# Scan layer: skip term in front of a projection, decays signalled in two parts, the first dx ahead of its step, GpSimd's inflow in front of its product

## The chip, the core and the metric

The kernel runs on one core of a Trainium2 chip. A core has a matrix engine (TensorE, PE in the rows; its weight loads are PEld), three elementwise engines (VectorE, DVE; ScalarE, ACT; GpSimd, POOL), and SyncE (SP), which here issues all DMA transfers. Each engine works through its own queue of instructions in order, and engines meet only at semaphores. The metric is the device time of one execution in microseconds; the engines' records of one execution are the profile.

## The reference

Two layers over an image tensor of 16 x 64 x 64 x 96. Layer 0 is a filtered convolution block and a quantized two-layer perceptron, layer 1 a Mamba block (a selective scan) and another perceptron, each with a normalization before it and a residual add behind. The part that matters here is the Mamba block:

```python
xz = einsum('blc,ec->ble', u, W_in);  xs, z = split(xz, 2)
xc = silu(sum(xp[:, k:k + L, :] * conv_w[:, k] for k in range(3)) + conv_b)
dbc = einsum('bld,ed->ble', xc, W_x)          # gives dt (6), B (16), C (16)
delta = softplus(einsum('blr,dr->bld', dt, W_dt) + b_dt)
dA = exp(delta[..., None] * A)                 # A = -exp(A_log), 16 states
dBu = delta[..., None] * B[:, :, None, :] * xc[..., None]
h = dA_t * h + dBu_t;  y = einsum('bdn,bn->bd', h, C_t)     # scan over the tokens
y = (y + xc * D) * silu(z)
out = einsum('bld,cd->blc', y, W_out)
```

`d_inner` is 192, the sequence of an image has 4096 tokens, and there are 16 images.

## The kernel before, in words

The four blocks run one after another. The Mamba block (`mamba_layer`) takes two images at a time in chunks of T = 512 tokens: 8 pairs of images with 8 chunks each, 64 chunks in all, numbered n. The 192 channels are three blocks j = 0, 1, 2 of 64. In the projections the 128 partitions hold a block of both images; in the scan they hold a block of one image for two of its 16 states. Two images with 16 states each thus give N = 16 steps i to a chunk (even ones for the first image, odd ones for the second), and each step has three scans, one for each block.

What happens in a step i of chunk n:

- ScalarE copies the row of B into PSUM (`copy_b`, L1440, for step i + 2) and computes the three decays exp(delta * A) of step i + 1 into three PSUM banks (`decay_of`, L1451). The banks are single, so each decay waits for the scan that reads the bank before it. The semaphore `decay_ready` counts one up when the third is done.
- VectorE makes the inflow (delta * xc) * B of step i + 1 for blocks 0 and 1 (`inflow_of`, L1295), and then runs the three scans of step i (`scan`, L1311).
- GpSimd saves the last column of the new states as the carry (L1597), waits for it, multiplies the states in place by the row of C (L1602, `part_ready`), and makes the inflow of block 2 for step i + 2 (L1581, `inflow_2_ready`).
- TensorE adds up the states of two steps (a pair) in three PSUM banks (`accumulate`, L1691), every second step. There are 8 state buffers.
- SyncE loads the rows of B and C, 4 buffers each.

Between these stands the preparation of chunk n + 1, given by the step at which each engine does each part. TensorE: projections into xc and the gate (`project_in`) in steps 0 to 3, the projection of dt, B and C (`project_dbc`, L1656, by w_x) and the skip term xc * D of chunk n (`skip`, L1684) in step 5, the three v = W_dt dt (`project_v`, L1665) in steps 5, 6 and 7, and `sum_delta` (L1676), four matmuls that add the terms of the softplus, in steps 9, 10 and 11. ScalarE: `silu_of_xc` and `silu_of_gate` (L1400, L1403) with a change of its function table before and after, `to_dbc` (L1408), two reads of each v (`to_v`, L1414 and L1415), exponentials and logarithms of the softplus (`to_e`, `to_log`, `to_back`, L1419 to L1430), and in steps 10 to 12 the copy of each finished delta out of PSUM (`to_delta`, L1434), each in front of the decays of the next step. VectorE multiplies it by xc in the same steps, between the second and the third scan (`to_dx`, L1316). All parts use one PSUM bank, bank 7, so a part must be read before the next is written: the second `sum_delta` waits for `to_delta` and `to_dx` of the first. SyncE spreads delta and dx to the partitions of the scan (`spread_out`, L1197, four transfers for each j) in steps 10 to 12.

The previous chunk is finished in the same loop: `to_gated` (L1322) in step 3, `project_out` (L1699) and `to_result` (L1327) in step 4; `skip` overwrites the banks of `project_out` and so waits for `to_result`.

A step of the queue never overtakes: what stands behind a waiting instruction on the same engine waits too. The bodies of the engines' loops are written out by hand for the 16 steps; the first chunk and the last two are outside the loop.

## Time and profile before

| | |
|---|---|
| median of 3 runs | 9658.5 us (9658.06 to 9674.27) |
| the profiled execution | 9656.46 us, its span 9654.6 us |
| busy share | TensorE 79%, VectorE 80%, ScalarE 64%, GpSimd 64% |
| scans (L1311) | 3072, 3733.9 us busy, 340.4 us idle before them, 339.5 for ScalarE's decays |
| products with C (L1602) | 1024, 3525.1 us, 3442 ns each |
| decays (L1451) | 3072, 1972.2 us, 709.2 us idle before them |
| a chunk in the loop, from one start of the statistics on VectorE to the next | 92.54 and 95.20 us in turn |
| around the skip in the chunk of rows 2 | the last projection matmul ends at 5008.44, the result adds of VectorE at 5009.22 |
| last 655 us | second perceptron and the end of the scan |

The Mamba block runs from about 2,950 to about 9,100 us of the span. A line of the page's list of groups has the line of the kernel, the engine, the operation, what is written and read, the count, the busy time and the mean of one, and then the idle time of the engine just before these instructions with what ended it. Such idle time costs the kernel something only where that engine is the one for which the others wait. The timeline has the single instructions in order of time; several in a row of one kind are merged, with their count.

### The profile page before, as it was taken

To read this page: it belongs to the slowest core of one execution; us is meant where nothing else is said; L and a number is where in the kernel's file an instruction comes from. 1 tells how busy PE (TensorE), PEld (TensorE's weight loads), DVE (VectorE), ACT (ScalarE), POOL (GpSimd) and SP (SyncE) were. 2 spreads that over 40 slices of the span, in tenths; PEclk is the share of its full clock that TensorE was granted. 3 is DMA by queue.
4 is the path that set the end of the run, shared out by engine and by line. 5 is a ranking of instruction groups with operands and counts; after the bars stand their busy time and mean duration, and the time that the engine had idled before them with its cause. 6 is when DMAs were issued, how large, how long until landed. Compare 5 with 4: busy or idle time off the path is not lost. (4 is left out here: it accounts for less than half of the span.)

```text
span 9654.6 us, 161394 instructions
## 1 busy us (share of the span) xinstructions
PE 7598.1 (79%) x38534; PEld 3976.5 (41%) x38534; DVE 7692.3 (80%) x10371; ACT 6139.3 (64%) x10118; POOL 6212.5 (64%) x5957
## 2 busy tenths in 40 slices
PE   7999999999665777777777777777777777777666
PEld 5777777777442232323223232322323232232244
DVE  4555555554895888888888888888888888888899
ACT  3544444444675766766666676666667666666577
POOL 0111101111684888888888888888888888888788
PEclk9999999999766888888888888888888888888776
DMA  2120221201232444444444444444444444444332
GB/s 38 37 40 14 40 40 27 40 14 26 84 97 80 134 128 138 125 139 129 134 136 128 138 125 139 129 134 136 128 138 125 139 129 134 136 128 136 100 96 93
DMA packets 759614, 977.48 MB, mean 101 GB/s; under 512 B 295737, under 2 KB 394810, under 8 KB 759450
## 3 DMA queue, kind: packets, MB, share of 16 engines
q1 hardware_dynamic: 759450, 975.39, 36.2%
q8 instruction: 91, 1.49, 0.1%
q14 instruction: 73, 0.60, 0.0%
HBM read 664.61 MB, written 109.05 MB: 80 GB/s over the span
## 5 line engine op out<-in xcount | busy, mean ns | idle before, releaser
L1311 DVE TENSOR_TENSOR_SCAN mamba_state<-mamba_ps,mamba_carry,mamba_inflow 128x512 f32<-128x512 f32 x3072 | 3733.9, 1266 | 340.4 <-ACT mamba_ps L1451 339.5
L1602 POOL TENSOR_TENSOR mamba_state<-mamba_state,mamba_c_all 128x1536 f32<-128x1536 f32 x1024 | 3525.1, 3442 | 188.1 <-POOL mamba_carry L1597 188.1
L1451 ACT ACTIVATE mamba_ps<-mamba_spread,mamba_a_neg 128x512 f32 (+1 forms) x3072 | 1972.2, 682 | 709.2 <-DVE mamba_state L1311 701.5
L1691 PE MATMUL mamba_ps<-mamba_state,mamba_fold 128*64 128x512 f32 x6144 | 1630.4, 630 | 102.3 <-POOL mamba_state L1602 102.0
L482 POOL COPY conv_staged<-conv_wide 64x240 f32 x640 | 286.9, 448 | 2108.7 <-PE conv_ps L506 1709.8
L1295 DVE TENSOR_TENSOR mamba_inflow<-mamba_spread,mamba_ps 128x1024 f32<-128x1024 f32 x1024 | 1250.3, 1221 | 156.8 <-DVE mamba_state L1311 50.0
L1581 POOL TENSOR_TENSOR mamba_inflow<-mamba_spread,mamba_b_all 128x512 f32<-128x512 f32 x1024 | 1303.2, 1273 | 2.3 <-DMA mamba_spread<-mamba_raw 2.3
L1645 PE MATMUL mamba_ps<-mamba_u_t,mamba_w_taps 96*64 96x512 f32 x2304 | 887.2, 736 | 302.2 <-ACT mamba_u_t L1387 213.2
L408 ACT ACTIVATE conv_slope<-conv_ps,conv_coef 128x500 f32<-128x500 f32 x960 | 730.7, 768 | 573.6 <-PE conv_ps L515 527.2
L283 DVE TENSOR_TENSOR conv_poly<-conv_ps,conv_slope 128x500 f32<-128x500 f32 x960 | 647.7, 678 | 536.8 <-ACT conv_slope L408 534.9
L1691 PEld LDWEIGHTS mamba_ps<-mamba_state,mamba_fold 128*64 128x64 f32 x6144 | 483.7, 144 | 1160.7 <-issue 897.5
L523 PEld LDWEIGHTS conv_ps<-conv_w_t,conv_poly 128*100 128x100 f32 x9600 | 884.0, 168 | 91.2 <-issue 77.0
L523 PE MATMUL conv_ps<-conv_w_t,conv_poly 128*100 128x96 f32 x9600 | 907.9, 253 | 0.0
L515 PE MATMUL conv_ps<-conv_fine,conv_w_t 97*128 97x500 f32 x1920 | 871.0, 590 | 18.4 <-DVE conv_fine L279 18.4
L1676 PE MATMUL mamba_ps<-mamba_raw,mamba_ident 128*128 128x512 f32 x768 | 516.1, 761 | 290.1 <-DVE mamba_raw L1316 286.4
L1597 POOL TENSOR_TENSOR mamba_carry<-mamba_state,mamba_ones 128x3 f32<-128x3 f32 x1024 | 201.6, 197 | 731.7 <-DVE mamba_state L1311 725.3
L1440 ACT COPY mamba_ps<-mamba_b_all 128x512 f32<-128x512 f32 x1024 | 613.1, 599 | 46.1 <-DVE mamba_inflow L1295 45.6
L1645 PEld LDWEIGHTS mamba_ps<-mamba_u_t,mamba_w_taps 96*64 96x64 f32 x2304 | 267.3, 164 | 771.6 <-issue 569.8
L830 ACT CAST mlp_h<-mlp_ps 128x512 f16<-128x512 f32 x768 | 423.3, 590 | 214.1 <-PE mlp_ps L931 212.9
L925 PE MATMUL mlp_ps<-mlp_ident,mlp_normed 128*96 128x128 f32 x1024 | 224.2, 359 | 394.6 <-DVE mlp_normed L782 386.0
L1656 PE MATMUL mamba_ps<-mamba_xc,mamba_w_x 128*76 (+1 forms) x384 | 308.3, 968 | 247.7 <-ACT mamba_xc L1400 247.7
L515 PEld LDWEIGHTS conv_ps<-conv_fine,conv_w_t 97*128 97x128 f32 x1920 | 341.0, 191 | 323.3 <-issue 320.5
(128 smaller groups left out, 11027.4 us busy)
## 6 DMA issues: line engine op xcount, KB each, us to landing
mamba_b_all<-bc_rows SPq DMA_DIRECT2D x2048, 128.0 KB, 2.8
mamba_c_all<-bc_rows SPq DMA_DIRECT2D x2048, 128.0 KB, 2.8
mamba_spread<-mamba_raw SPq DMA_DIRECT2D x768, 256.0 KB, 4.0
mlp_tok<-x SPq DMA_DIRECT2D x256, 192.0 KB, 2.4
conv_raw<-in_x SPq DMA_DIRECT2D x16, 1536.0 KB, 15.6
conv_image<-in_x SPq DMA_DIRECT2D x32, 768.0 KB, 9.1
x<-conv_image SPq DMA_DIRECT2D x32, 768.0 KB, 7.4
x<-mlp_result SPq DMA_DIRECT2D x128, 192.0 KB, 1.9
```

Of the source, the lines that this page charges most:

```text
L283: v.tensor_tensor(poly[:, odd, j, :], ps[:, 2 + j, 0:GN], slope[:, j, :], ALU.mult).then_inc(emptied[2 + j], 1)
L408: s_.activation(slope[:, j, :], ps[:, 2 + j, 0:GN], ACT.Identity, bias=coef[:, j, 1:2], scale=coef[:, j, 2:3]).then_inc(slope_ready, 1)
L515: t.matmul(ps[:, 2 + j, 0:GN], w1_t[:, j * 128:(j + 1) * 128], fine[:, odd, :], start=True, stop=True).then_inc(filled[2 + j], 1)
L523: ins = t.matmul(ps[0:GRID, 5 + odd, g * C:(g + 1) * C], poly[:, odd, j, g * GRID:(g + 1) * GRID], w2_t[:, j, :], start=j == 0, stop=j == ...
L1295: v.tensor_tensor(inflow[:, i % 2, 0:DVE_J, :], spread_of(n, i % 2, 1)[:, 0:DVE_J, :], ps[:, B_BANK, :].unsqueeze(1).to_broadcast([128, DV ...
L1311: v.tensor_tensor_scan(state[:, i % STATES, j, :], ps[:, DECAY_BANK + j, :], inflow[:, i % 2, j, :], start, ALU.mult, ALU.add).then_inc(st ...
L1440: s_.copy(ps[:, B_BANK, :], b_all[:, i % C_SLOTS, :]).then_inc(b_copied, 1)
L1451: ins = s_.activation(ps[:, DECAY_BANK + j, :], spread_of(n, i % 2, 0)[:, j, :], ACT.Exp, scale=a_neg[:, j, i // 2:i // 2 + 1])
L1581: g_.tensor_tensor(inflow[:, i % 2, DVE_J:JB, :].rearrange("p j t -> p (j t)"), spread_of(n, i % 2, 1)[:, DVE_J, :], b_all[:, i % C_SLOTS, :],
L1602: g_.tensor_tensor(state[:, i % STATES, :, :], state[:, i % STATES, :, :], c_all[:, i % C_SLOTS, :].unsqueeze(1).to_broadcast([128, JB, T] ...
L1645: ins = t.matmul(ps[rows, BANK_7, :], w_taps[:, tap, j * 64:(j + 1) * 64], u_t[:, b, tap:tap + T], start=tap == 0, stop=tap == TAPS - 1)
L1691: ins = t.matmul(ps[64 * b:64 * b + 64, j, :], fold[:], state[:, (pair * 2 + b) % STATES, j, :], start=False, stop=pair == N // 2 - 1)
```

## The change

Five edits, all in the Mamba block's loops.

On TensorE, `skip(n)` stands in front of `project_dbc(n + 1)` in step 5, and in step 6 the second `project_v` in front of the sum of pair 1. On ScalarE, `decay_of` now counts `decay_ready` up after the decays of block 1 and of block 2, so twice in a step; VectorE's first two scans wait for the first signal and the third scan for the second. The first `to_delta` moves on ScalarE from step 10 to step 9, still in front of the decays (now those of step 10), and the first `to_dx` on VectorE from between the scans of step 10 to ahead of them. On GpSimd the inflow for step i + 2 stands between the carry and the product with C, no longer behind the product. The move of `silu_of_gate` under another condition changes nothing in its order.

```diff
@@ scan (VectorE)
-                dve.wait_ge(decay_ready, u + 1)
+                dve.wait_ge(decay_ready, u * 2 + 1)
...
-                        if i in (10, 11, 12) and prepare:
+                        if i in (11, 12) and prepare:
                             to_dx(n + 1, i - 10)
                         dve.wait_ge(inflow_2_ready, u + 1)
+                        dve.wait_ge(decay_ready, u * 2 + 2)
@@ body (VectorE)
+                    if i == 10 and not last:
+                        to_dx(n + 1, 0)
                     scan(n, i, not last)
@@ decay_of (ScalarE)
-                ins.then_inc(decay_ready, 1)
+                    if j > 0:
+                        ins.then_inc(decay_ready, 1)
@@ body (ScalarE)
-                    if i == 5 and not last:
-                        silu_of_gate(n + 1)
-                    if i in (10, 11, 12) and not last:
-                        to_delta(n + 1, i - 10)
+                        if i == 5:
+                            silu_of_gate(n + 1)
+                        if i in (9, 11, 12):
+                            to_delta(n + 1, max(i - 10, 0))
@@ body (GpSimd)
+                    if i < N - 2:
+                        inflow_of(n, i + 2)
+                    elif not last:
+                        inflow_of(n + 1, i + 2 - N)
                     pool.wait_ge(carry_saved, u + 1)
...
                                      ALU.mult).then_inc(part_ready, 1)
-                    if i < N - 2:
-                        inflow_of(n, i + 2)
-                    elif not last:
-                        inflow_of(n + 1, i + 2 - N)
@@ body (TensorE)
                     if i == 5:
+                        skip(n)
                         if not last:
                             project_dbc(n + 1)
-                        skip(n)
                         accumulate(n, 0)
...
                     if i == 6:
-                        accumulate(n, 1)
                         if not last:
                             project_v(n + 1, 1)
+                        accumulate(n, 1)
```

TensorE's queue in steps 5 to 8 of the first chunk, before (`mamba_w_x` is `project_dbc`, `mamba_d_diag` the skip, `mamba_fold` a pair sum of six matmuls, `mamba_w_dt` a v):

```order
L1656 MATMUL mamba_ps<-mamba_xc,mamba_w_x 76x512 x3
L1684 MATMUL mamba_ps<-mamba_xc,mamba_d_diag 128x512 x3
L1691 MATMUL mamba_ps<-mamba_state,mamba_fold 64x512 x6
L1665 MATMUL mamba_ps<-mamba_dbc,mamba_w_dt 128x512
L1691 MATMUL mamba_ps<-mamba_state,mamba_fold 64x512 x6
L1665 MATMUL mamba_ps<-mamba_dbc,mamba_w_dt 128x512 x2
L1691 MATMUL mamba_ps<-mamba_state,mamba_fold 64x512 x12
```

and of the change:

```order
L1688 MATMUL mamba_ps<-mamba_xc,mamba_d_diag 128x512 x3
L1660 MATMUL mamba_ps<-mamba_xc,mamba_w_x 76x512 x3
L1695 MATMUL mamba_ps<-mamba_state,mamba_fold 64x512 x6
L1669 MATMUL mamba_ps<-mamba_dbc,mamba_w_dt 128x512 x2
L1695 MATMUL mamba_ps<-mamba_state,mamba_fold 64x512 x6
L1669 MATMUL mamba_ps<-mamba_dbc,mamba_w_dt 128x512
L1695 MATMUL mamba_ps<-mamba_state,mamba_fold 64x512 x12
```

The skip has moved ahead of the w_x product, and the second v ahead of the second pair sum.

ScalarE's queue from the decays of step 9 to those of step 11 of the first chunk, before (`mamba_ps<-mamba_spread` are decays, `mamba_raw<-mamba_ps` a delta copied, `mamba_logs` and `mamba_back` terms of the softplus):

```order
L1424 ACTIVATE mamba_logs<-mamba_raw 128x1024
L1425 ACTIVATE mamba_back<-mamba_raw 128x1024
L1451 ACTIVATE mamba_ps<-mamba_spread,mamba_a_neg 128x512 x3
L1430 ACTIVATE mamba_back<-mamba_back 128x1024
L1365 ACTIVATE mamba_log_var<-mamba_var_eps 128x8
L1367 ACTIVATE mamba_guess<-mamba_log_var 128x8
L1440 COPY mamba_ps<-mamba_b_all 128x512
L1434 COPY mamba_raw<-mamba_ps 128x512
L1451 ACTIVATE mamba_ps<-mamba_spread,mamba_a_neg 128x512 x3
```

and of the change:

```order
L1427 ACTIVATE mamba_logs<-mamba_raw 128x1024
L1428 ACTIVATE mamba_back<-mamba_raw 128x1024
L1437 COPY mamba_raw<-mamba_ps 128x512
L1454 ACTIVATE mamba_ps<-mamba_spread,mamba_a_neg 128x512 x3
L1433 ACTIVATE mamba_back<-mamba_back 128x1024
L1368 ACTIVATE mamba_log_var<-mamba_var_eps 128x8
L1370 ACTIVATE mamba_guess<-mamba_log_var 128x8
L1443 COPY mamba_ps<-mamba_b_all 128x512
L1454 ACTIVATE mamba_ps<-mamba_spread,mamba_a_neg 128x512 x3
```

The first delta now stands ahead of the decays of step 10 and of the last term, and not behind them.

VectorE's queue at steps 9 to 11 of the first chunk, of the change (the scans are listed as SCALAR_TENSOR_TENSOR; `mamba_raw<-mamba_ps,mamba_xc` is a dx):

```order
L1312 SCALAR_TENSOR_TENSOR mamba_state<-mamba_ps,mamba_carry,mamba_inflow 128x512 x3
L1295 TENSOR_TENSOR mamba_inflow<-mamba_spread,mamba_ps 128x1024
L1317 TENSOR_TENSOR mamba_raw<-mamba_ps,mamba_xc 128x512
L1312 SCALAR_TENSOR_TENSOR mamba_state<-mamba_ps,mamba_carry,mamba_inflow 128x512 x3
L1295 TENSOR_TENSOR mamba_inflow<-mamba_spread,mamba_ps 128x1024
```

The first dx stood between the second and the third scan of step 10 and now stands ahead of the first.

## Rows read from the trace of the kernel before

**Rows 1.** Waits of VectorE, 3,500 to 9,000 us: waits for whom: total us, times, longest
```profile
DVE mamba_state L1311 <- ACT mamba_ps L1451: 313.2, 148, 5.4
DVE mamba_raw L1316 <- ACT mamba_raw L1434: 183.2, 118, 2.7
```

**Rows 2.** Timeline of VectorE, one chunk: start us, us, engine, line, operation, count, [idle before]
```profile
5017.28 3.63 DVE L1311 TENSOR_TENSOR_SCAN mamba_state<-mamba_ps,mamba_carry,mamba_inflow 128x512 f32<-128x512 f32 x3
...
5021.04 1.22 DVE L1295 TENSOR_TENSOR mamba_inflow<-mamba_spread,mamba_ps 128x1024 f32<-128x1024 f32 x1
...
5026.11 3.63 DVE L1311 TENSOR_TENSOR_SCAN mamba_state<-mamba_ps,mamba_carry,mamba_inflow 128x512 f32<-128x512 f32 x3 [3.85 <-ACT mamba_ps L1451]
...
5031.01 3.63 DVE L1311 TENSOR_TENSOR_SCAN mamba_state<-mamba_ps,mamba_carry,mamba_inflow 128x512 f32<-128x512 f32 x3
...
5041.41 2.46 DVE L1311 TENSOR_TENSOR_SCAN mamba_state<-mamba_ps,mamba_carry,mamba_inflow 128x512 f32<-128x512 f32 x2 [0.53 <-ACT mamba_ps L1451]
...
5051.36 0.69 DVE L1316 TENSOR_TENSOR mamba_raw<-mamba_ps,mamba_xc 128x512 f32<-128x512 f32 x1 [1.97 <-ACT mamba_raw L1434]
...
5060.87 3.63 DVE L1311 TENSOR_TENSOR_SCAN mamba_state<-mamba_ps,mamba_carry,mamba_inflow 128x512 f32<-128x512 f32 x3
```

**Rows 3.** Timeline of VectorE, the next chunk, step 7
```profile
5120.18 3.63 DVE L1311 TENSOR_TENSOR_SCAN mamba_state<-mamba_ps,mamba_carry,mamba_inflow 128x512 f32<-128x512 f32 x3 [5.37 <-ACT mamba_ps L1451]
```

**Rows 4.** Timeline of ScalarE, the chunk of rows 2
```profile
5017.03 0.57 ACT L1408 COPY mamba_dbc<-mamba_ps 76x512 f32<-76x512 f32 x1
...
5022.85 0.69 ACT L1414 ACTIVATE mamba_raw<-mamba_ps,mamba_b_dt 128x512 f32<-128x512 f32 x1 [4.76 <-PE mamba_ps L1665]
...
5024.00 1.91 ACT L1451 ACTIVATE mamba_ps<-mamba_spread,mamba_a_neg 128x512 f32 x3
...
5039.93 1.28 ACT L1451 ACTIVATE mamba_ps<-mamba_spread,mamba_a_neg 128x512 f32 x2
...
5041.15 1.04 ACT L1430 ACTIVATE mamba_back<-mamba_back 128x1024 f32<-128x1024 f32 x1
...
5050.64 0.59 ACT L1434 COPY mamba_raw<-mamba_ps 128x512 f32<-128x512 f32 x1 [2.99 <-PE mamba_ps L1676]
...
5051.12 1.31 ACT L1451 ACTIVATE mamba_ps<-mamba_spread,mamba_a_neg 128x512 f32 x2
```

**Rows 5.** Timeline of TensorE, the same chunk
```profile
5012.25 4.21 PE L1656 MATMUL mamba_ps<-mamba_xc,mamba_w_x 128*76 x6 [3.81 <-ACT mamba_xc L1400]
...
5016.29 2.74 PE L1684 MATMUL mamba_ps<-mamba_xc,mamba_d_diag 128*128 x6
...
5021.69 1.12 PE L1665 MATMUL mamba_ps<-mamba_dbc,mamba_w_dt 12*128 12x512 f32 x2
...
5029.15 4.29 PE L1691 MATMUL mamba_ps<-mamba_state,mamba_fold 128*64 128x512 f32 x12
...
5033.70 2.79 PE L1691 MATMUL mamba_ps<-mamba_state,mamba_fold 128*64 128x512 f32 x12 [0.27 <-POOL mamba_state L1602]
...
5036.43 1.13 PE L1676 MATMUL mamba_ps<-mamba_raw,mamba_ident 128*128 128x512 f32 x2
...
5039.11 1.02 PE L1676 MATMUL mamba_ps<-mamba_back,mamba_ident 128*128 128x512 f32 x2
...
5044.63 2.05 PE L1676 MATMUL mamba_ps<-mamba_raw,mamba_ident 128*128 128x512 f32 x2 [4.50 <-DVE mamba_raw L1316]
```

**Rows 6.** Busy time by stretch: us, busy of each engine, granted clock, DMA
```profile
5011.70:5015.10 3.40, 2.85 (x4) 1.05 (x5) 3.27 (x3) 3.38 (x4) 2.80 (x4) 0.50 0.30 70
```

**Rows 7.** Timeline of GpSimd, the same chunk, step 7
```profile
5029.82 0.20 POOL L1597 TENSOR_TENSOR mamba_carry<-mamba_state,mamba_ones 128x3 f32<-128x3 f32 x1 [3.77 <-DVE mamba_state L1311]
...
5030.19 3.45 POOL L1602 TENSOR_TENSOR mamba_state<-mamba_state,mamba_c_all 128x1536 f32<-128x1536 f32 x1 [0.18 <-POOL mamba_carry L1597]
...
5033.60 1.28 POOL L1581 TENSOR_TENSOR mamba_inflow<-mamba_spread,mamba_b_all 128x512 f32<-128x512 f32 x1
```

**Rows 8.** DMA issues of SyncE, the same chunk, last spread
```profile
5062.25 3.38 SPq L1197 DMA_DIRECT2D mamba_spread<-mamba_raw  x4
```

## The prediction, as it was made before the changed kernel ran

> **What bounds the kernel now.** I read the page's busy table and its costliest groups first, then the waits of VectorE, then the timelines of the four compute engines over one chunk of the scan layer. A chunk is 512 tokens of two images; 64 of them take the layer, and each has 16 steps. I write T7 for the moment at which the scans of step 7 start; all times inside a chunk are those of one chunk near 5,000 us, with the leading 50 left off (T7 = 26.11).
>
> A step on VectorE is one inflow product and three scans, and takes 4.90 us where nothing waits (26.11 to 31.01, [rows 2]). Over 5,500 us VectorE waits 313 us for ScalarE's decays and 183 us for its deltas [rows 1]. All other work of the layer runs beside VectorE, so what counts is which of these two waits gets shorter. In the chunk shown, VectorE stands still 3.85 us ahead of T7; in the next one it is 5.37 us [rows 2, 3]. Chunks come in these two kinds in turn. After T7 there are waits at T10 (0.53 us), at the second dx (1.97) [rows 2] and smaller ones.
>
> Why T7 is late can be followed backward. Decays of step 7 start at 24.00 on ScalarE, behind the two reads of the first v (start 22.85, after 4.76 us of idling for TensorE) [rows 4]. TensorE made that v at 21.69, since the product with w_x (12.25, 4.21 us), the skip term (16.29, 2.74) and the sum of pair 0 stood ahead [rows 5]. Yet ScalarE's copy of dbc, which v needs, began at 17.03 [rows 4]. The w_x product started after 3.81 us in which TensorE waited for xc [rows 5], and it ran at the lower clock: the granted clock of 11.7 to 15.1 was 0.50 of 2.4 GHz [rows 6].
>
> **The change, part by part.**
>
> *Skip ahead of w_x.* The skip needs only xc of the current chunk and the result adds of the previous one, which end about 0.9 us after the last projection matmul; so it fits into the 3.81 us of waiting. It takes 2.74 us at the upper clock [rows 5], from about 9.3 to 12.05, just when xc is there (12.2). TensorE has then hardly idled, so I let w_x run at the upper clock, 6 matmuls like the skip's 6, 2.7 us: end 14.8. The sum of pair 0 takes 2.8 us (one stands in [rows 5]): 17.6. The copy of dbc is on ScalarE, not moved, 17.03 to 17.60 [rows 4]. v starts at 17.7 instead of 21.69, four us earlier. Its matmul to ScalarE's read is 1.16 us (21.69 to 22.85): 18.86. Reads take 1.15 (22.85 to 24.00): decays of step 7 start at 20.0, the first two end at 21.3 (1.31 us, [rows 4]). VectorE wants them at 21.04 + 1.14 = 22.18 [rows 2]. So T7 falls from 26.11 to 22.2, and the whole wait goes; in the other kind of chunk likewise (5.37). Mean: 4.61 us per chunk. What is late next has 0.9 us to spare.
>
> *Decays signalled in two parts.* Worth one decay, 0.6 us, of slack ahead of the first scan. At T7 that is cover, not gain. At T10 the 0.53 us wait would vanish, but the next edit decides T10.
>
> *GpSimd's inflow ahead of the product with C.* The product of step 7 now starts behind the inflow. Before: carry at T7 + 3.71, product + 4.08, end + 7.53 [rows 2, 7]. Now the inflow's 1.28 us comes in, and the 0.18 us for the carry is covered by it: end T7 + 8.7, about 1.15 later. GpSimd's own step falls from about 5.0 us to about 4.8, under VectorE's 4.90; no VectorE wait in the rows is GpSimd's, so I cost this gain at nothing. The inflow of the next chunk's step 0 now comes at T14 + 3.9 and needs the last spread: SyncE issues that at T13 + 1.4 and takes 3.4 us for it (62.25, [rows 8]), done 4.0 us before it is asked for. If it lands a microsecond late, that delays only a product, for which nobody on VectorE waits within several steps.
>
> *First delta and dx ahead of their step.* The first delta (ScalarE) now stands ahead of the decays of step 10, and the first dx (VectorE) ahead of the scans. The delta waits for TensorE's four-term sum, and that for the sum of pair 3, which waits for the product of step 7. Chain from T7: 8.75; pair sum 2.73 (33.70 to 36.43); terms 3.72 (36.43 to 40.13) [rows 5]: delta at T7 + 15.25. Delta to decays 0.48, two decays 1.31, to the scan 0.2 (39.93 + 1.28 against 41.41, [rows 2, 4]): T10 = T7 + 17.2. The first dx, 0.72 us behind its delta, is over by then. Before, T10 was T7 + 15.30. So this edit with the one above costs 1.9 us here. It gives it back at the second dx: there TensorE no longer waits for the first dx (before at 44.63, T7 + 18.5) but for ScalarE's second `back`, which stands behind the decays of step 10 and one 1.04 us instruction [rows 4]: T7 + 18.7. So the four terms start where they did, take the 6.0 us they did (44.63 to 50.64, at the lower clock, [rows 4, 5]), and the second dx comes at T7 + 25.4 against 25.25 before. From there on the queues are as they were: T13 is T7 + 35.05 against 34.76 (60.87 - 26.11). Cost of both edits: 0.3 us per chunk, with its ends in the rivals: a gain of 1.5 if the terms keep the upper clock, a cost of about 4 if everything on TensorE's path loses it. I take 0.3, since the rows that it comes from are the terms' own.
>
> *Late TensorE behind the v's.* With the second v now ahead of the sum of pair 1, both wait for ScalarE's first reads. That pair sum took 2.79 us or 4.29 us [rows 5] by the clock. At 4.29 the third v, the logarithms and the decays of step 9 come some 0.3 us past the 0.9 us of slack; I add 0.3 us.
>
> Sum: 4.61 - 0.3 - 0.3 = 4.0 us for each of the 63 chunks that prepare another: 252 us. The profiled execution took 9656.5 us (span 9654.6), the median of the runs is 9658.5: **9405 us**.
>
> The Trainium skill, "TensorE: Matmul & The Clock Gate", section "HAM oscillation — how this bites in real kernels", says that a TensorE whose bursts are parted by waits falls to half clock again and again and pays it at the start of each burst. The trace agrees at w_x: 4.21 us and a clock of 0.50 after 3.81 us of idling. By it the moved skip saves more than its place, and by it also the new pauses ahead of the sum of pair 3 speak against the change.
>
> **The rivals.**
> 1. *The lower clock moves into the new chain (26%).* TensorE now has pauses between the v's and, waiting for the later product of step 7, about 1.5 to 3 us ahead of the sum of pair 3. Pair sum and terms (6.45 us) stand on the path to T10. For it: a pause of 1.36 us was enough for 4.29 instead of 2.79 us. Against it: a pair sum at the lower clock ends later and closes the next pause; before, just that happened, and the sum of pair 3 ran in 2.79 us. Price: 1.5 us (one pair sum) or more: 2.5 us left per chunk, 158 us, 9500.
> 2. *The terms of the second delta run at the upper clock (10%).* Their pause is now 3.5 us instead of 4.50 [rows 5]. They would take 3.72 instead of 6.0 us, and no dx behind the first would be waited for: T13 is then T10 and three steps and two dx of 0.69 us, T7 + 17.2 + 14.7 + 1.4 = 33.3 instead of 35.05. Gain 5.8 us per chunk, 365 us, 9295.
> 3. *The gain is used up (5%).* If both the pair sum and the terms ran wholly at the lower clock, T10 would come 1.5 to 2.8 plus 2.3 us later: about what T7 gave. 9650.
> 4. *Slower (7%).* The skip itself stands at the lower clock and now ahead of w_x. Skip 5.1 us and w_x 5.4, from 9.3 on, end at 19.8 instead of 16.3; the pair sum 4.3: 24.1; v starts at 24.1, 2.4 us later than before. The split signal gives 0.6 back, so T7 is 1.8 us later than before, and 0.3 more behind it, 130 us, 9790. It decides from a clock lost by about 9.3; against it speaks that the projection has just kept TensorE busy for 6 us.
>
> That the change doesn't do what it says I can exclude: each of the moved instructions stands where it is meant to.
>
> **How the numbers follow.** Own forecast 52% (9340 to 9465), rivals 26, 10, 5 and 7%. A measurement of this kernel tells about 0.2%, 19 us, from no change. Faster: 52 + 26 + 10 = 88%; within: rival 3, 4%, its remaining 1% to slower: 8%. Range: down towards rival 2 and through most of rival 1 (2.4 us lost per chunk): 9320 to 9560.
>
> **What would show it.** Right: no wait, or under 0.5 us, ahead of the scans of step 7; w_x in about 2.7 us with no long pause before it; T10 at T7 + 17, with VectorE waiting some 1 us for the first delta ahead of the first dx and then for the decays; the second dx at T7 + 25.4; chunks of about 90 us where they were 92.5 and 95.2. Wrong: T10 past T7 + 19 with pair 3's sum over 3 us (rival 1), terms of the second delta under 4.5 us (rival 2), or w_x over 4 us (rival 4). The waits of VectorE should fall from 496 us to about 260 per 5,500 us.

## The result, and the profile after

The changed kernel takes 9292.2 us (median of 4 runs, 9284.1 to 9297.2) against 9660.9 us of the kernel before beside it: a ratio of 0.9616 (95% interval 0.9602 to 0.9631), 369 us less. The forecast was 9405 us with a range of 9320 to 9560: the direction was right, but the gain came out at 369 us instead of 252 and the time lies below the range.

The busy table of the page of after, engine by engine (busy us, share of the span of 9282.1 us, instructions):

```profile
PE 7442.2 (80%) x38534; PEld 3914.6 (42%) x38534; DVE 7686.4 (83%) x10371; ACT 6145.0 (66%) x10118; POOL 6197.5 (67%) x5957
```

VectorE still sets the pace; it does the same work in a shorter span. The gain lies in what it waits for. VectorE's waits over 5,200 us inside the scan layer (3,500 to 8,700; line waited at, releaser, us in total, times, longest), first of the kernel before:

```profile
DVE mamba_state L1311 <- ACT mamba_ps L1451: 295.1, 138, 5.4
DVE mamba_raw L1316 <- ACT mamba_raw L1434: 170.4, 110, 2.7
```

and of after:

```profile
DVE mamba_raw L1317 <- ACT mamba_raw L1437: 102.9, 134, 1.3
DVE mamba_state L1312 <- ACT mamba_ps L1454: 48.5, 88, 1.3
```

The wait for decays has shrunk from 295 to 49 us, and that for deltas from 170 to 103 us. Together they are 151 us instead of 466 over these 5,200 us, where the forecast had 496 fall to about 260 over 5,500 us.

Two groups of TensorE over the same stretch show where TensorE ran more often at the upper clock. Lines of TensorE's matmuls (shape, count, then busy us, mean ns, and idle time before them), of before:

```profile
L1656 PE MATMUL mamba_ps<-mamba_xc,mamba_w_x 128*76 x336 | 268.9, 966 | 213.5 <-ACT mamba_xc L1400 213.5
...
L1676 PE MATMUL mamba_ps<-mamba_logs,mamba_ident 128*128 128x512 f32 x332 | 218.7, 748 | 0.0
```

and of after:

```profile
L1680 PE MATMUL mamba_ps<-mamba_logs,mamba_ident 128*128 128x512 f32 x354 | 212.6, 687 | 0.0
...
L1660 PE MATMUL mamba_ps<-mamba_xc,mamba_w_x 128*76 (+1 forms) x348 | 160.4, 597 | 0.0
```

A w_x matmul takes 597 ns instead of 966, and it no longer waits for xc. A matmul of this part of a delta's terms takes 687 ns instead of 748: more of them now run at the upper clock.

The chain that the prediction followed can be read in one chunk of after, with T7 (start of the scans of step 7) at 5082.12. TensorE's timeline (start, us, work, idle time before it and releaser):

```profile
5069.57 2.84 PE L1688 MATMUL mamba_ps<-mamba_xc,mamba_d_diag 128*128 x6 [1.05 <-DVE mamba_tok L1328]
5072.25 2.74 PE L1660 MATMUL mamba_ps<-mamba_xc,mamba_w_x 128*76 x6
...
5077.64 1.12 PE L1669 MATMUL mamba_ps<-mamba_dbc,mamba_w_dt 12*128 12x512 f32 x2
...
5100.62 1.13 PE L1680 MATMUL mamba_ps<-mamba_raw,mamba_ident 128*128 128x512 f32 x2 [3.46 <-ACT mamba_back L1433]
...
5103.30 1.02 PE L1680 MATMUL mamba_ps<-mamba_back,mamba_ident 128*128 128x512 f32 x2
```

The skip and w_x stand back to back at the upper clock (2.84 and 2.74 us), where w_x took 4.21 us [rows 5]. VectorE's timeline of that chunk, scans of steps 6 and 7, then the first dx, the scans of step 10, the second dx and the scans of step 13:

```profile
5077.25 3.60 DVE L1312 TENSOR_TENSOR_SCAN mamba_state<-mamba_ps,mamba_carry,mamba_inflow 128x512 f32<-128x512 f32 x3
...
5082.12 3.62 DVE L1312 TENSOR_TENSOR_SCAN mamba_state<-mamba_ps,mamba_carry,mamba_inflow 128x512 f32<-128x512 f32 x3
...
5097.98 0.69 DVE L1317 TENSOR_TENSOR mamba_raw<-mamba_ps,mamba_xc 128x512 f32<-128x512 f32 x1 [1.11 <-ACT mamba_raw L1437]
5099.12 3.63 DVE L1312 TENSOR_TENSOR_SCAN mamba_state<-mamba_ps,mamba_carry,mamba_inflow 128x512 f32<-128x512 f32 x3 [0.45 <-ACT mamba_ps L1454]
...
5106.39 0.66 DVE L1317 TENSOR_TENSOR mamba_raw<-mamba_ps,mamba_xc 128x512 f32<-128x512 f32 x1
...
5115.00 3.62 DVE L1312 TENSOR_TENSOR_SCAN mamba_state<-mamba_ps,mamba_carry,mamba_inflow 128x512 f32<-128x512 f32 x3
```

Step 7 follows step 6 after 4.87 us without a wait; before, 3.85 us of waiting stood there, 5.37 in the other kind of chunk [rows 2, 3]. T10 is T7 + 17.0, and the second dx comes at T7 + 24.27 with no wait at all, where it had waited 1.97 us [rows 2]. TensorE's rows show why: after a pause of 3.46 us the four terms of the second delta went from 5100.62 to 5104.32, in 3.7 us. Yet in another chunk, after the same pause, they took 5.4 us:

```profile
5012.53 1.12 PE L1680 MATMUL mamba_ps<-mamba_raw,mamba_ident 128*128 128x512 f32 x2 [3.47 <-ACT mamba_back L1433]
5013.49 1.76 PE L1680 MATMUL mamba_ps<-mamba_logs,mamba_ident 128*128 128x512 f32 x2
5015.04 1.91 PE L1680 MATMUL mamba_ps<-mamba_raw,mamba_ident 128*128 128x512 f32 x2
5016.75 1.18 PE L1680 MATMUL mamba_ps<-mamba_back,mamba_ident 128*128 128x512 f32 x2
```

The busy time by stretch has the granted clock of both (length, busy PE, PEld, DVE, ACT, POOL, then the clock, DMA share, GB/s):

```profile
5100.60:5104.30 3.70, 3.68 (x10) 1.49 (x10) 3.57 (x4) 2.89 (x7) 2.70 (x10) 1.00 0.36 108
5012.50:5018.00 5.50, 5.47 (x10) 2.17 (x12) 5.37 (x5) 3.36 (x8) 4.50 (x10) 0.69 0.54 153
```

A clock of 1.00 is 2.4 GHz throughout; 0.69 says that 1.2 GHz was granted for most of the stretch.

After has four kinds of chunk, which follow each other in the order 88.64, 88.20, 88.10, 86.63 us (twice the first of them is left out), where before had two in turn. From the timelines (us; T7 − T6 is the distance of two steps' scans, the others are distances from T7):

| kernel | chunk length | T7 − T6 | T10 | second terms: start, length | T13 |
|---|---|---|---|---|---|
| before | 92.54 / 95.20 | 8.83 / 10.36 | 15.3 | 18.52, 6.0 / 6.7 | 34.76 / 35.51 |
| after, 1 chunk in 4 | 86.63 | 4.87 | 17.0 | 18.5, 3.7 | 32.88 |
| after, 1 in 4 | 88.64 | 5.85 | 17.0 | 18.5, 5.1 | 33.89 |
| after, 1 in 4 | 88.20 | 4.87 | 17.3 | 18.8, 5.4 | 34.45 |
| after, 1 in 4 | 88.10 | 4.87 | 17.0 | 18.5, 5.4 | 34.16 |

The mean chunk went from 93.87 to 87.89 us: 5.98 us, times 63 chunks 377 us, of which the runs show 369. Of the 5.98, step 7 gave 4.48 (a mean T7 − T6 of 5.11 instead of 9.60), the stretch from T7 to T13 gave 1.29 (33.84 instead of 35.13), and 0.21 lies elsewhere in the chunk.

### The profile page after: what moved, and what is told of

Read it like the earlier page. It is cut to its first block and busy times, and to the rows that moved or that the text cites. A ratio compares the mean times of both kernels' runs of the same rounds, so it can differ in the third digit from the quotient of the medians.

```text
span 9282.1 us, 163333 instructions
## 1 busy us (share of the span) xinstructions
PE 7442.2 (80%) x38534; PEld 3914.6 (42%) x38534; DVE 7686.4 (83%) x10371; ACT 6145.0 (66%) x10118; POOL 6197.5 (67%) x5957
## 5 line engine op out<-in xcount | busy, mean ns | idle before, releaser
L1695 PE MATMUL mamba_ps<-mamba_state,mamba_fold 128*64 128x512 f32 x6144 | 1669.7, 646 | 182.6 <-POOL mamba_state L1610 182.6
L1649 PE MATMUL mamba_ps<-mamba_u_t,mamba_w_taps 96*64 96x512 f32 x2304 | 863.7, 717 | 301.7 <-ACT mamba_u_t L1390 212.7
L1680 PE MATMUL mamba_ps<-mamba_raw,mamba_ident 128*128 128x512 f32 x768 | 458.3, 681 | 228.1 <-ACT mamba_back L1433 222.0
L1633 PE MATMUL mamba_ps<-mamba_ident,mamba_normed 128*96 128x128 f32 x512 | 111.5, 357 | 362.3 <-ACT mamba_u_t L1390 320.7
```

The costliest lines, as they stand in the source:

```text
L1649: ins = t.matmul(ps[rows, BANK_7, :], w_taps[:, tap, j * 64:(j + 1) * 64], u_t[:, b, tap:tap + T], start=tap == 0, stop=tap == TAPS - 1)
L1695: ins = t.matmul(ps[64 * b:64 * b + 64, j, :], fold[:], state[:, (pair * 2 + b) % STATES, j, :], start=False, stop=pair == N // 2 - 1)
```

## The experiments

Each edit is against the kernel before or the changed one, as said. All ratios are to the kernel before, run beside them.

### 1. The skip term alone

```diff
 (kernel before, TensorE)
                     if i == 5:
+                        skip(n)
                         if not last:
                             project_dbc(n + 1)
-                        skip(n)
```

> The kernel before with only the skip moved ahead of the w_x product. My theory (the wait ahead of step 7 is the skip and the slow w_x product in front of the first v): that wait goes, 4.6 us per chunk, and the second delta's terms still stand at the lower clock behind a pause of 4.5 us, so about 290 us: 9370. Rival (the split signal or another edit was needed for it): over 9450.

Measured: 9338.2 us, ratio 0.9667 (0.9651 to 0.9683). The kernel before took 9657.8 us beside it, so this one move of an instruction group gives 320 of the 369 us; the theory held, and the time is 32 us under the 9370 that I expected. Every chunk is 88.75 us long, T7 − T6 is 4.90 with no wait, and T13 is T7 + 34.85, near what it was before. The other edits together bring about 46 us.

### 2. The skip term behind w_x again, all else as changed

```diff
 (changed kernel, TensorE)
                     if i == 5:
-                        skip(n)
                         if not last:
                             project_dbc(n + 1)
+                        skip(n)
```

> The changed kernel with the skip behind the w_x product again. Theory: the split signal takes 0.6 us off the wait ahead of step 7 and the rest of it comes back, 3.3 and 4.8 us, 9540 to 9560. Rival (the other edits carry a large part of the gain by themselves): under 9450.

Measured: 9550.1 us, ratio 0.9883 (0.9867 to 0.9900). The wait ahead of step 7 is back: 4.36 us in each chunk. The group of w_x over the same 5,200 us:

```profile
L1660 PE MATMUL mamba_ps<-mamba_xc,mamba_w_x 128*76 x342 | 302.7, 1057 | 240.0 <-ACT mamba_xc L1403 240.0
```

With the idle time back ahead of it, a w_x matmul takes 1057 ns. So the skip's place is worth 258 us with the other edits there, and 320 us alone. The parts don't add up. At step 7 the move alone takes T7 − T6 from 9.60 to 4.90; with the other edits there it goes from 9.31 to a mean of 5.11. And T13 comes 0.28 us earlier by the move alone, but only 0.11 (33.95 to 33.84) with the others there.

### 3. Is it the place or the clock? The skip twice

The skip is computed once ahead of w_x and thrown away, and once more where it stood before, so that w_x finds a busy TensorE but nothing is saved behind it.

```diff
 (kernel before, TensorE)
                     if i == 5:
+                        wait_past(pe, gated_ready, n)
+                        pe.wait_ge(result_ready, n * 2 + SEED)
+                        settle(pe)
+                        for j in range(JB):
+                            t.matmul(ps[:, j, :], d_diag[:, j, :], slot_of(xc, n)[:, j, :], start=True, stop=True)
                         if not last:
                             project_dbc(n + 1)
                         skip(n)
```

> The kernel before with a second copy of the skip's matmuls ahead of the w_x product, the true skip staying behind it. It parts clock from order: w_x then runs at the upper clock, but the skip still stands between it and the first v. Theory: w_x 2.7 us instead of 4.2 to 5.4, the first v starts 3.1 us behind the start of step 6's scans instead of 4.4 and 5.9, and T7 - T6 is 7.5 us instead of 8.8 and 10.4: about 2.3 us per chunk, 9510. Rival (the order alone matters): 9658.

Measured: 9549.9 us, ratio 0.9884 (0.9867 to 0.9900). The gain of 109 us is clear of the noise, but smaller than I expected. TensorE's timeline of a chunk:

```profile
5070.78 2.84 PE L1740 MATMUL mamba_ps<-mamba_xc,mamba_d_diag 128*128 x6 [1.11 <-DVE mamba_tok L1327]
5073.47 2.79 PE L1656 MATMUL mamba_ps<-mamba_xc,mamba_w_x 128*76 x6
5076.10 2.74 PE L1684 MATMUL mamba_ps<-mamba_xc,mamba_d_diag 128*128 x6
...
5081.49 1.12 PE L1665 MATMUL mamba_ps<-mamba_dbc,mamba_w_dt 12*128 12x512 f32 x2
```

The extra work in front took no time from w_x; it made it faster: 2.79 us instead of 4.21. T7 − T6 is 7.41 in every chunk, where it was 9.60 in the mean and is 4.90 with the skip moved. So of the 4.70 us that the move gives at step 7, 2.19 come from the clock and the start of w_x, and 2.51 from the 2.74 us of the skip that no longer stand behind it. The second dx still waits 2.66 us here, and its terms run at the lower clock in every chunk (6.7 us), so that T13 is T7 + 35.45 instead of a mean of 35.13, which takes part of the gain back.

The Trainium skill, "TensorE: Matmul & The Clock Gate", section "HAM oscillation — how this bites in real kernels", warns that bursts parted by waits fall to half the clock; filling the wait is the reverse of that, and 966 against 602 ns for a w_x matmul agrees:

```profile
L1656 PE MATMUL mamba_ps<-mamba_xc,mamba_w_x 128*76 x342 | 159.3, 602 | 0.0
```

Not every such wait cost the clock here: the second delta's terms of the changed kernel kept the upper clock behind 3.46 us in one chunk of four.

### 4. GpSimd's product first again

```diff
 (changed kernel, GpSimd)
-                    if i < N - 2:
-                        inflow_of(n, i + 2)
-                    elif not last:
-                        inflow_of(n + 1, i + 2 - N)
                     pool.wait_ge(carry_saved, u + 1)
...
                                      ALU.mult).then_inc(part_ready, 1)
+                    if i < N - 2:
+                        inflow_of(n, i + 2)
+                    elif not last:
+                        inflow_of(n + 1, i + 2 - N)
```

> The changed kernel with GpSimd's inflow behind the product again. Theory: the product of step 7 ends 1.15 us earlier, and it stands on the path to T10 (product, pair sum, four terms, first delta, decays): T10 comes at T7 + 15.9 instead of 17.0, 1.1 us per chunk, 9220. Rival (GpSimd's shorter step gives more than the late product takes): 9292 or slower.

Measured: 9313.3 us, ratio 0.9643 (0.9627 to 0.9659), 21 us slower than the changed kernel. (The two intervals just touch, 0.9627 against 0.9631, but the four times, 9309.6 to 9318.8, all lie above the changed kernel's 9284.1 to 9297.2.) My theory missed, sign and all. The chain did move as I had it: in 51 of the loop's last 58 chunks T10 fell from T7 + 17.0 to 16.12, and the terms of the second delta start at T7 + 17.62 instead of 18.5. But in 44 of them they then end later:

```profile
5111.69 2.07 PE L1680 MATMUL mamba_ps<-mamba_raw,mamba_ident 128*128 128x512 f32 x2 [3.47 <-ACT mamba_back L1433]
5113.56 1.91 PE L1680 MATMUL mamba_ps<-mamba_logs,mamba_ident 128*128 128x512 f32 x2
...
5116.97 1.49 PE L1680 MATMUL mamba_ps<-mamba_back,mamba_ident 128*128 128x512 f32 x2
```

6.8 us from the first to the last, nearly all at the lower clock, after a pause of the same 3.47 us. T13 is T7 + 34.66 in such a chunk; the mean is 34.37, against 33.84 in the changed kernel. A chain that starts 0.9 us earlier ends 0.5 us later in the mean, since its last burst runs at the lower clock. It isn't so in every chunk: in 7 of the 58 the terms took 5.1 us, and T13 was T7 + 32.9. Against the 0.5 us stands 0.2 at step 7: here no chunk waits there.

### 5. Delta and dx inside their step again

```diff
 (changed kernel; VectorE, then ScalarE)
-                        if i in (11, 12) and prepare:
+                        if i in (10, 11, 12) and prepare:
                             to_dx(n + 1, i - 10)
...
-                    if i == 10 and not last:
-                        to_dx(n + 1, 0)
...
-                        if i in (9, 11, 12):
-                            to_delta(n + 1, max(i - 10, 0))
+                        if i in (10, 11, 12):
+                            to_delta(n + 1, i - 10)
```

> The changed kernel with the first delta and first dx back in step 10. Theory: T10 then does not wait for the first delta and comes at T7 + 15, the first dx finds its delta, and the second terms start at T7 + 18.4 about as now. If they run at the upper clock, T13 comes 1.5 us earlier per chunk, 9200; if the later start costs the clock in all chunks, 9370. Rival (the move of the dx is where the unforeseen part of the gain comes from): 9400, that is, 110 us slower than the changed kernel.

Measured: 9252.2 us, ratio 0.9577 (0.9561 to 0.9593): 40 us faster than the changed kernel. This part of the change costs time. Of the two cases that I had named for the second terms, upper and lower clock, both came. T10 falls to T7 + 14.68, with no wait. VectorE's first and second dx in one chunk:

```profile
5093.58 0.69 DVE L1317 TENSOR_TENSOR mamba_raw<-mamba_ps,mamba_xc 128x512 f32<-128x512 f32 x1 [0.55 <-ACT mamba_raw L1435]
...
5100.55 0.69 DVE L1317 TENSOR_TENSOR mamba_raw<-mamba_ps,mamba_xc 128x512 f32<-128x512 f32 x1 [1.37 <-ACT mamba_raw L1435]
```

The first dx waits 0.55 us; in the changed kernel it waits 1.11 and the scans behind it 0.45 more. In every second chunk the second dx waits 1.37 us, its terms at the lower clock (5.4 us); in the others they take 3.7 us, the second dx doesn't wait, and T13 is T7 + 32.45. Six chunks of the 62, one in every ten, are longer still, 91.0 us.

### 6. One signal for the decays

```diff
 (changed kernel; VectorE, then ScalarE)
-                dve.wait_ge(decay_ready, u * 2 + 1)
+                dve.wait_ge(decay_ready, u + 1)
...
-                        dve.wait_ge(decay_ready, u * 2 + 2)
...
-                    if j > 0:
-                        ins.then_inc(decay_ready, 1)
+                ins.then_inc(decay_ready, 1)
```

> The changed kernel with one signal after the third decay. Theory: T10 waits for a third decay, 0.6 us more in each chunk, and step 7 keeps little slack: 40 to 60 us slower, 9330 to 9350. Rival (the split is cover only, without a price): 9292.

Measured: 9339.3 us, ratio 0.9670 (0.9653 to 0.9686), 47 us slower than the changed kernel, as expected. T10 is 17.66 instead of 17.0, which is the 0.6 us of one decay. Chunks are 89.32 and 88.17 us in turn. What the split signal is worth without the move of the delta was not run.

### 7. Keep the clock up in the pause ahead of the second delta

Three matmuls with weights of zero add nothing to sums that are being formed, and fill TensorE's pause of 3.46 us (`zeros` is a tile of 128x128, cleared once at the start).

```diff
 (changed kernel, TensorE)
+            def fill(n, count):
+                for k in range(count):
+                    t.matmul(ps[:, k % JB, :], zeros[:], slot_of(xc, n)[:, k % JB, :], start=False, stop=False)
...
+                    if i == 10 and not last:
+                        pe.wait_ge(delta_ready, (n + 1) * JB + 1)
+                        fill(n, 3)
                     if i in (9, 10, 11) and not last:
                         sum_delta(n + 1, i - 9)
```

> The changed kernel with three matmuls more on TensorE per chunk, zero weights added into the banks of the sum, in the pause between the first and the second delta's terms. Theory (what I priced wrongly is the clock of the second terms, and a part of the chunks still pays it): the terms take 3.7 us in every chunk, T13 is T7 + 32.9 in all of them, 1.3 us less on average, 9210. Rival (the length of these terms has nothing to do with TensorE's pause, or more matmuls only cost time): 9290 or more.

Measured: 9231.5 us, ratio 0.9558 (0.9542 to 0.9574): 61 us faster than the changed kernel, with more work. The starts are those of the changed kernel (T10 at 17.0, terms at 18.5), but the terms end at T7 + 22.2 and T13 is T7 + 32.88 in all chunks of the loop behind the first two. The changed kernel's mean of 33.84 less 32.88 is 0.96. The mean chunk went from 87.89 to 87.06, 0.83 less, times 63 is 52 us: the clock in these terms explains most of the gain. The group of the first of them over 5,200 us, changed kernel and then this one:

```profile
L1680 PE MATMUL mamba_ps<-mamba_raw,mamba_ident 128*128 128x512 f32 x708 | 420.4, 678 | 207.3 <-ACT mamba_back L1433 204.4 <-DVE mamba_raw L1317 1.8
```

```profile
L1682 PE MATMUL mamba_ps<-mamba_raw,mamba_ident 128*128 128x512 f32 x708 | 378.3, 616 | 8.9 <-DVE mamba_raw L1319 8.3
```

678 ns fell to 616, and the 204 us of idling for `back` are gone.

### 8. The first delta's terms ahead of pair 3

The sum of pair 3 (2.8 us) stands on the path to T10, waiting for GpSimd; the terms don't need it.

```diff
 (changed kernel, TensorE)
+                    if i == 9 and not last:
+                        sum_delta(n + 1, 0)
                     if i in (9, 11, 13):
                         accumulate(n, (i - 3) // 2)
-                    if i in (9, 10, 11) and not last:
+                    if i in (10, 11) and not last:
                         sum_delta(n + 1, i - 9)
```

> The changed kernel with the first delta's four terms ahead of the sum of pair 3 on TensorE. Theory: the terms no longer wait for GpSimd's product of step 7 and end near T7 + 13.7, T10 is T7 + 15.7, and the sum of pair 3 then fills the pause ahead of the second terms, so these keep the upper clock: T13 at T7 + 31.8, 2.0 us less per chunk, 9140 to 9170. Rival (the pause only moves and the clock is lost elsewhere): 9250 to 9290.

Measured: 9267.5 us, ratio 0.9589 (0.9573 to 0.9605), only 25 us faster than the changed kernel: the rival's time, and the intervals of the two touch. In about one chunk of three it went as I meant: T10 at T7 + 15.72, T13 at T7 + 31.61, a chunk of 85.4 to 85.8 us. TensorE has a pause of 2.6 to 2.7 us ahead of the first terms in all of them. In the other two of three, 88.6 us long, the terms behind it run at the lower clock:

```profile
5014.19 1.51 PE L1680 MATMUL mamba_ps<-mamba_raw,mamba_ident 128*128 128x512 f32 x2 [2.62 <-ACT mamba_back L1433]
5015.50 1.92 PE L1680 MATMUL mamba_ps<-mamba_logs,mamba_ident 128*128 128x512 f32 x2
...
5018.56 1.02 PE L1680 MATMUL mamba_ps<-mamba_back,mamba_ident 128*128 128x512 f32 x2
```

They take 5.4 us, and VectorE pays at the first dx, 2.06 us here and 2.39 in the third kind of chunk:

```profile
5020.41 0.69 DVE L1317 TENSOR_TENSOR mamba_raw<-mamba_ps,mamba_xc 128x512 f32<-128x512 f32 x1 [2.06 <-ACT mamba_raw L1437]
```

### 9. The same with the pause filled

```diff
 (kernel of experiment 8, TensorE)
                     if i == 9 and not last:
+                        fill(n, 3)
                         sum_delta(n + 1, 0)
```

> The kernel of e8 (first terms ahead of the sum of pair 3) with three matmuls of zero weights in the pause ahead of the first terms. Theory: in e8 every second chunk had these terms at the lower clock behind a pause of 2.6 us (85.5 and 88.6 us in turn); with the pause filled all chunks take 85.5 us, 2.4 less than the changed kernel's mean of 87.9, 9140. Rival (the clock falls elsewhere, at the v's): 9200 or more.

Measured: 9152.9 us, ratio 0.9476 (0.9460 to 0.9491): 139 us faster than the changed kernel, and 115 us faster than experiment 8, by three matmuls of zeros. TensorE in one chunk, from the filler on:

```profile
4960.10 2.84 PE L1695 MATMUL mamba_ps<-mamba_xc,mamba_zeros 128*128 x6
4962.88 1.12 PE L1682 MATMUL mamba_ps<-mamba_raw,mamba_ident 128*128 128x512 f32 x2
...
4966.51 2.79 PE L1701 MATMUL mamba_ps<-mamba_state,mamba_fold 128*64 128x512 f32 x12
4970.05 1.12 PE L1682 MATMUL mamba_ps<-mamba_raw,mamba_ident 128*128 128x512 f32 x2 [0.74 <-ACT mamba_back L1435]
```

The time is 13 us above what I expected. All of these rows are at the upper clock, and the sum of pair 3 now stands in what was the next pause: 0.74 us is left of it. VectorE's wait at the dx over 5,200 us is

```profile
DVE mamba_raw L1319 <- ACT mamba_raw L1439: 4.5, 10, 0.7
```

where the changed kernel has 102.9. T13 is T7 + 31.6 in 49 of the loop's last 58 chunks; 7 of the others have the wait of 0.90 us ahead of step 7 that the changed kernel has too.

### 10. A filler between the v's as well

```diff
 (kernel of experiment 9, TensorE)
                     if i == 6:
                         if not last:
+                            fill(n, 1)
                             project_v(n + 1, 1)
```

> As e9, and one matmul of zero weights between the first and the second v. Theory: the sum of pair 1 (4.5 us in the changed kernel) gets the upper clock too, but nothing on VectorE waits for it; 0 to 15 us less than e9, 9130. Rival (the pause at the v's is what still costs in e9): 50 us less than e9.

Measured: 9148.8 us (9146.7 to 9164.4), ratio 0.9476 (0.9460 to 0.9491). This is the lowest median, 1.5% under the changed kernel, but it can't be told from experiment 9. The mean granted clock of the profiled runs rose from 0.898 to 0.907, and the sum of pair 1, behind the filler, takes 2.79 us in more than half of the chunks, where the changed kernel has 4.3 to 5.4. But VectorE gains nothing by it: already in experiment 9 it waited ahead of step 9 in only 2 of 58 chunks.

### 11. Delta inside its step, and filled

```diff
 (kernel of experiment 5, TensorE)
+                    if i == 10 and not last:
+                        fill(n, 4)
                     if i in (9, 10, 11) and not last:
                         sum_delta(n + 1, i - 9)
```

> The kernel of e3 (first delta and dx in step 10) with four matmuls of zero weights ahead of the second terms. Theory: e3 had 86.2 and 88.0 us in turn, the longer ones by second terms at the lower clock; now all take 86.2, 9190. Rival: 9250, as e3.

(`fill` is that of experiment 7.) Measured: 9220.7 us, ratio 0.9548 (0.9532 to 0.9564), 31 us faster than experiment 5 and 31 us slower than I expected. The terms now take 3.7 us in all chunks. But 27 of the loop's last 58 chunks are some 87.8 us long instead of 86.21. In 23 of them the wait ahead of step 7 is 0.90 us and T10 comes at T7 + 15.22 instead of 14.68; all 23, and no other, have the skip at the lower clock (4.53 us). It is the wait that one chunk in four of the changed kernel has too. In the other 4, T10 comes at T7 + 16.2.

### 12. Pair 1's sum ahead of the second v again

```diff
 (changed kernel, TensorE)
                     if i == 6:
+                        accumulate(n, 1)
                         if not last:
                             project_v(n + 1, 1)
-                        accumulate(n, 1)
```

> The changed kernel with the sum of pair 1 ahead of the second v again. My prediction charged 0.3 us per chunk for this edit. Theory: the sum fills the pause between the v's, runs at the upper clock and ends 21.5 us into the chunk where the second v then starts 1.4 us later; the reads of the second v still end ahead of step 8's decays. So the time is the same within 20 us apart from the clock of the later terms: 9270 to 9310. Rival (the second v's place is worth something): 9340.

Measured: 9272.9 us, ratio 0.9605 (0.9589 to 0.9621). As expected, the times are about the same: the median is 19 us under that of the changed kernel, but the intervals (0.9602 to 0.9631 for the changed one) overlap. So what this order of the two is worth can't be told from nothing, and no gain from it is to be seen.

## Why the prediction was wrong

**Skip ahead of w_x: right.** The forecast was 2.7 us for w_x, T7 − T6 of 4.9 and 4.61 us per chunk less. Measured: 2.74 or 2.79 us, 4.87 in three chunks of four, and 4.48 us per chunk less. Experiment 1 alone gives 320 of the 369 us; experiment 3 shows that place and clock each carry about half of what step 7 gains.

**Split signal and GpSimd's order: mechanism right, worth misjudged.** The split was called slack, and no gain was put on it; beside the other edits it is worth 47 us (experiment 6), since T10 in this kernel waits for the decays in every chunk. GpSimd's product of step 7 ended at T7 + 8.6 against the forecast 8.7, and the new wait of the inflow for the last spread came, though the forecast had the data there 4.0 us before it. VectorE has no wait for GpSimd over the same stretch, so it had no direct effect there:

```profile
POOL mamba_inflow L1585 <- DMA mamba_spread<-mamba_raw: 76.9, 57, 2.3
```

That the order is worth 21 us to the kernel (experiment 4) was not in the forecast, which had it as a cost; it moves the chain as forecast, and the worth comes by the clock behind it.

**First delta and dx: the failed step.** The chain was right up to its last link: T10 at T7 + 17.0 to 17.3 (forecast 17.2), 1.11 us of waiting for the first delta (about 1), the second terms' start at 18.5 to 18.8 (18.7). The link that missed is "take the 6.0 us they did", at the lower clock. I took the terms of the second delta from the rows of before, and these were measured behind a pause of 4.50 us [rows 5], while the same paragraph's own starts implied a shorter one. The pause was 3.46 us; the terms took 3.7 us in one chunk of four and 5.1 to 5.4 in the rest, 4.9 in the mean. The mean T13 is T7 + 33.84, not 35.05. This is rival 2, given 10%: it came in full in one chunk of four (T13 at 32.88; the rival said 33.3) and in part in the others. That the rival's time of 9295 is 3 us from the measured one is luck: it had the terms at the upper clock in every chunk, and its T13 was 0.54 us too early against the mean, but the kernel before was taken 0.37 too early as well (next paragraph), and smaller errors made up the rest. Experiment 7 leaves the starts where they are, changes the clock of these terms, and the whole kernel moves by 61 us; experiment 4 shows it going the other way. The shorter pause by itself is not shown as the reason for the upper clock: behind 3.47 us, experiment 4 had 6.8 us. The sum also has a slip: with the second dx at T7 + 25.4 and the 9.51 us from it to T13 in [rows 2], T13 is 34.9, not 35.05, so 0.14 of the miss is arithmetic.

**Means over the chunk kinds.** T13 of before was taken from one kind of chunk (34.76). The other kind had 35.51, the mean is 35.13; by that the gain was undercounted by 0.37 us per chunk, 23 us of the 117 missed.

**Late TensorE behind the v's: size right, by luck.** 0.3 us per chunk was taken off for a late third v and decays of step 9. That came in one chunk of four, the one of 88.20 us, where the sum of pair 1 took 5.39 us and VectorE waited 0.60 us ahead of step 9:

```profile
5256.99 5.39 PE L1695 MATMUL mamba_ps<-mamba_state,mamba_fold 128*64 128x512 f32 x12
```

```profile
5267.86 3.63 DVE L1312 TENSOR_TENSOR_SCAN mamba_state<-mamba_ps,mamba_carry,mamba_inflow 128x512 f32<-128x512 f32 x3 [0.60 <-ACT mamba_ps L1454]
```

Of it 0.3 us are left at T10 and T13, 0.07 in the mean over the four kinds. The larger part is another: a 0.90 us wait ahead of step 7 in the chunk of 88.64 us, where T7 − T6 is 0.99 us longer, 0.25 in the mean. It stands behind a skip at the lower clock (4.53 us), not behind a late v as argued:

```profile
5156.22 4.53 PE L1688 MATMUL mamba_ps<-mamba_xc,mamba_d_diag 128*128 x6 [1.62 <-DVE mamba_tok L1328]
```

```profile
5169.74 3.63 DVE L1312 TENSOR_TENSOR_SCAN mamba_state<-mamba_ps,mamba_carry,mamba_inflow 128x512 f32<-128x512 f32 x3 [0.90 <-ACT mamba_ps L1454]
```

So rival 4's mechanism, the skip at the lower clock, exists in a mild form. The two go together without exception: of the last 58 chunks of the loop in the changed kernel 13 have such a skip, the same 13 have the wait, and experiment 11 has both in the same 23. No run changed that skip's clock by itself.

**The sum.** Per chunk, forecast against measured: step 7 4.31 (4.61 less the allowance) against 4.48; T7 to T13 −0.3 against +1.29; rest 0 against 0.21. Most of the difference of 1.97 is the middle term: about 1.07 for the terms' clock, 0.37 for the chunk kinds and 0.14 for the slip.

**The range** ended at 9320 because rival 2 had 10% and its time of 9295 was left outside. The two rivals on this clock, one for losing it in the chain and one for keeping it, were weighed 26 to 10 with little in the rows to prefer either; a range that took in both would have held the time.

## What to carry to other kernels

In a loop whose TensorE bursts are parted by waits, price each burst at both clocks and let the range hold both: a burst's duration in the trace belongs to the schedule it was measured in, and may not hold once the starts and pauses ahead of it move. The length of the pause alone doesn't tell it: the same pause came with 3.7, 5.4 and 6.8 us. A pause ahead of a burst on the critical path is a place for work, first for real work that is ready (the skip, 320 us), then even for matmuls with zero weights (61 and 115 us). And try edits alone and in pairs: of the five parts here the skip was worth 320 us alone, the split signal 47 and GpSimd's order 21 beside the others, the move of the delta cost 40, and the order of the second v could not be told from nothing.

## What the runs showed of the hardware

- The same pause gave different clocks: after 3.46 to 3.47 us of idling, the terms of the second delta took 3.7 us in one chunk of the changed kernel, 5.4 in another, and 6.8 in experiment 4.
- Chunk lengths settle to fixed values: 88.75 us throughout in experiment 1, 92.16 in experiments 2 and 3 alike though they were built from different kernels, two kinds in turn before, four kinds in a cycle after. An edit that moves a start by 0.9 us can move the chunk into another pattern; this makes small edits' worth hard to add up. What picks the clock behind equal pauses, and so the pattern, stays open: no run varied the pause alone.
- Extra matmuls made the kernel faster in experiments 3, 7 and 9, by 109, 61 and 115 us against the kernel without them.
